# A gated residual block on eight cores: the bias rows of its first stage made in two halves, on other engines

## The chip, the cores and the metric

The kernel runs on all 8 cores of one Trainium2 chip. Each core runs the same program on inputs rolled by its own index and writes one of the eight batch rows. The metric is the device time in microseconds, which is that of the slowest core.

## What is computed

Inputs are `x` and a context, both 8 x 256 x 256. Four residual steps follow each other:

```python
x = x + tanh(g_xattn[0]) * _L0_xattn_ref(_layernorm(x), ctx, L0_xattn_W, L0_xattn_b)
x = x + tanh(g_ffn[0])   * _L0_ffn_ref(_layernorm(x), w_gate, w_up, w_down)      # quantised
x = x + tanh(g_xattn[1]) * _L1_xattn_ref(ctx, _layernorm(x), L1_xattn_W, L1_xattn_b)
x = x + tanh(g_ffn[1])   * _L1_ffn_ref(_layernorm(x), ...)                       # mixture of experts
```

The change touches the first step, whose body is

```python
W1 = W[:, :256]; W2 = W[:, 256:]
part1 = einsum('bld,ed->ble', x1, W1)
part2 = einsum('bld,ed->be', x2, W2) / x2.shape[1]
return part1 + part2[:, None, :] + b
```

So each of the eight batches has one bias row of 256 numbers, the context's sum over its 256 positions times W2, plus b. Every core needs all eight, since the quantisation of the second step takes a maximum over the whole of x. The gate weights of the second step are themselves quantised in blocks of 32 (scale, round, clip, scale back) in the same stretch of time.

## The kernel before

It is written by hand in one block, with one instruction stream per engine and semaphores between them, so an engine does its instructions strictly in the order written. SP issues the loads. `x` is kept as 16 tiles of 128 x 256, two per batch `b`; `xc` is x after the first step, up to a shift per row that is put off.

In the first stage TensorE waits for the attention weight `w0` and makes its mean over the columns (line 1258, `a_wmean`); `a_turn(b)` transposes the two tiles of a batch into PSUM, ScalarE copies them out (`x_turned`, 1007), and `a_product(b)` multiplies them with the scaled weight `w0s` (1274, eight records). VectorE makes the layer norm's statistics (`a_stats(h)`, four tiles at a time, 528 to 540), the centred and scaled weight (547 to 557), and takes each product out of PSUM with the row's scale (`a_product_in(b)`, 568). GpSimd subtracts the means from x (380) and makes the reciprocal roots (`pow_half`, 372).

The bias rows: ScalarE sums the context over positions (`context_sum(b)`, 1013, two instructions per batch, the first four batches need `ld_ctx[0]`, the others `ld_ctx[1]`). When all eight are summed, TensorE multiplies the sums with W2 (1299) and VectorE runs a chain of five dependent instructions on 8 partitions (587 to 595): add b, scale by the tanh gate with a sum, mean, high part `rbh`, low part `rbl`. TensorE then spreads each row over 128 partitions with selector matmuls (1309, 16 of them, `a_sel`). Even batches get their row from PSUM on VectorE (`a_largest(b)`, 606, then the maximum of absolute values, 610); for odd batches ScalarE copies the row out (`bias_out`, 1042), GpSimd adds it (`add_bias`, 403, `a_odd`) and VectorE takes the maximum. ScalarE makes squares with row sums of the result (`squares(b)`, 1053, `a_ss`).

The gate weights `wg` go through VectorE's block maxima and reciprocals (`weight_scale(0, wg)`, 512 to 516, `w_inv`), GpSimd's scaling (`weight(0, wg)`, 386, `w_mul`), ScalarE's rounding (`weight_round`, 1018), VectorE's clip (520), ScalarE's rounding off (`weight_integer`, 1022, `w_sub`) and VectorE's scaling back in three thirds (`gate_weight_value(h)`, 626). On GpSimd `weight(0, wg)` stands ahead of the four `add_bias`.

The stage ends with GpSimd's last reciprocal root (`rstd_of(6, 8, 3)`, 409 and 372, needs all 16 squares) and VectorE's line 646, which makes the maximum over everything. From it come the scale (639 to 653), the rounded x (`x_quant`, 658), its transposes (`f_turn`), the first gate product (1380) and the loop of split products (line 1239), on which TensorE then runs.

Of the kernel before, what the change touches and what calls it, by code (L numbers as in the profile page):

```python
# [56 lines left out]
def gated_block_kernel(nc, a, out):  # L57
    with ExitStack() as ctx:
# [39 lines left out]
        b0 = gbuf[0:NB, 5632:5888]  # L98
        rbh = over("rbh", [NB, D], "gbuf", 5888); rbl = over("rbl", [NB, D], "gbuf", 3328)
        rbs = gbuf[0:NB, 6144:6400]  # L100
# [15 lines left out]
        gates = sb("gates", [P, 4]); tg = sb("tg", [P, 4])  # L116
# [3 lines left out]
        rbm = sb("rbm", [NB, 4]); shift = sb("shift", [P, TB])  # L120
# [88 lines left out]
        a_wmean = sem("a_wmean"); a_w0 = sem("a_w0"); a_csum = sem("a_csum"); a_rbmm = sem("a_rbmm"); a_rb = sem("a_rb")  # L209
        a_sel = sem("a_sel"); a_rbB = sem("a_rbB"); a_var = sem("a_var"); a_rstd = sem("a_rstd"); a_xm = sem("a_xm")  # L210
# [78 lines left out]
        def _(sp):  # L289
# [16 lines left out]
            sp.dma_start(wg, a["L0_ffn_w_gate"]).then_inc(ld_wg, 16)  # L306
            sp.dma_start(wud[:, 0], a["L0_ffn_w_up"]).then_inc(ld_wud, 16)
# [46 lines left out]
        def _(pool):  # L354
# [41 lines left out]
            weight(0, wg)  # L396
# [101 lines left out]
        def _(dve):  # L498
# [43 lines left out]
            a_stats(0)  # L542


            dve.wait_ge(a_wmean, 1)
# [9 lines left out]
            for k in range(KD):  # L555
                nc.vector.tensor_scalar(w0s[:, k, :], w0c[:, k, :], wbar[:, k:k + 1], tg[:, 0:1], ALU.subtract, ALU.mult)
# [3 lines left out]
            a_stats(2)  # L560

            def a_product_in(b):
# [4 lines left out]
                for t in range(TB * b, TB * b + TB):  # L567
# [4 lines left out]
            a_product_in(0)  # L572

            dve.wait_ge(a_smm, 1)
            then(nc.vector.tensor_tensor(shift[:], ps[:, 5, D:D + 2 * TB].rearrange("p (t i) -> p t i", i=2)[:, :, 0], rs[:, 0:TB],
                                         ALU.mult))
            after()
            then(nc.vector.tensor_tensor(shift[:], shift[:], mv[:, 0:TB, 0], ALU.add))
# [6 lines left out]
            dve.wait_ge(ld_b0, 16)  # L585
            dve.wait_ge(a_rbmm, 1)
            then(nc.vector.scalar_tensor_tensor(b0, ps[0:NB, 5, 0:D], 1.0 / S, b0, ALU.mult, ALU.add))
            after()
            then(nc.vector.tensor_scalar(rbs, b0, tg[0:NB, 0:1], None, ALU.mult, ALU.add, accum_out=rbm[:, 0:1]))
            after()  # L590
            then(nc.vector.tensor_scalar(rbm[:, 1:3], rbm[:, 0:1].to_broadcast([NB, 2]), 1.0 / D, None, ALU.mult))
            after()
            then(nc.vector.tensor_scalar(rbh[:], rbs, rbm[:, 1:2], None, ALU.subtract))
            after()
            nc.vector.scalar_tensor_tensor(rbl[:], rbs, rbm[:, 1:2], rbh[:].bitcast(F32), ALU.subtract, ALU.subtract).then_inc(a_rb, 1)
            a_product_in(3)
            a_product_in(4)
            a_product_in(5)

            def a_largest(b):  # L600
                if b % 2 == 0:
# [3 lines left out]
                    bias = bank2(6 + i // 2)[:, i % 2, :].unsqueeze(1).to_broadcast([P, TB, D])  # L605
# [390 lines left out]
        def _(act):  # L996
# [26 lines left out]

            for b in range(4):
                x_turned(b)
            context_sum(0)
            context_sum(1)
            x_turned(4)
            x_turned(5)
# [677 lines left out]
```

## Time and profile before

| | us |
|---|---|
| median of 3 runs | 246.89 (245.65 to 246.94) |
| the profiled execution | 247.2 |
| its span on the slowest core (core 1) | 245.3 |
| spans of all cores | 238.3 to 245.3 |
| TensorE busy in the span | 200.2 (82%) |
| VectorE busy | 183.5 (75%) |
| ScalarE busy | 145.2 (59%) |
| GpSimd busy | 123.4 (50%) |

The profile follows one execution. In it PE is TensorE's matmuls, PEld its weight loads, DVE is VectorE, ACT ScalarE, POOL GpSimd, SPq the load queue's issue; L1274 is line 1274 of the kernel. In square brackets or behind the last bar stands the time for which the engine was idle before, and what ended it. A window's row has the stretch, its length, the busy time and number of instructions of PE, PEld, DVE, ACT and POOL, then TensorE's granted clock as a share of full speed, the busy share of the DMA engines and GB/s. Matmul records overlap, so a row's length is taken from the start of the first to the end of the last. An fp32 matmul leaves two records, a transpose one. A group by line and form has its busy time in us and the mean of one in ns.

### The profile page before, as it was taken

The page shows a single profiled execution, that of the slowest core. Times are in us where ns is not written, and L with a number is a line of the kernel's source. Part 1 is how long each engine was busy: PE and PEld are TensorE (multiplying, and loading weights), DVE is VectorE, ACT ScalarE, POOL GpSimd, SP SyncE. Part 2 cuts the span into 40 slices and gives each one's busy share as a digit, 9 for nine tenths or more (in the row PEclk, how much of TensorE's full clock was granted, in tenths as well). Part 3 has the DMA queues.
Part 4 walks back from the last instruction along what each step waited for, and adds up shares of the span by engine and source line. Part 5 has one row for each costly group of instructions (what it writes and reads, how often), then busy time and mean ns, then how long its engine had stood idle before and what let it go on. Part 6 is the DMA issues. An engine that isn't in the chain of part 4 may idle for free.

```text
span 245.3 us, 3265 instructions; the slowest of 8 cores (238.3 to 245.3 us)
## 1 busy us (share of the span) xinstructions
PE 200.2 (82%) x1108; PEld 169.0 (69%) x1108; DVE 183.5 (75%) x400; ACT 145.2 (59%) x261; POOL 123.4 (50%) x129
## 2 busy tenths in 40 slices
PE   0399299159999999999994158998699999989994
PEld 0388068158788887888884157777688797779994
DVE  0388389969998855799999599576467968685565
ACT  2066627825779745999999599672135540065451
POOL 5158347720354600999993399190499000363341
PEclk9999779657999999999999659999779999999999
DMA  5999551000000002000005995000000410000001
GB/s 115 311 312 235 207 146 38 1 0 0 0 3 0 0 4 86 0 0 0 3 0 159 309 322 238 3 0 1 0 3 0 120 32 0 0 0 3 1 0 43
DMA packets 7183, 16.52 MB, mean 67 GB/s; under 512 B 2264, under 2 KB 4864, under 8 KB 6656
## 3 DMA queue, kind: packets, MB, share of 16 engines
q1 hardware_dynamic: 6864, 16.32, 21.7%
q8 instruction: 8, 0.13, 0.2%
q10 hardware_dynamic: 304, 0.01, 0.1%
q14 instruction: 7, 0.06, 0.1%
HBM read 15.28 MB, written 1.05 MB: 67 GB/s over the span
## 4 chain that ended last, share of the span: by engine, by line
PE 39%; DVE 25%; ACT 13%; DMA 8%; issue 6%; POOL 5%; SPq 2%; DVEq 0%; POOLq 0%; ACTq 0%
PE ps L1239 17%; DMA ubuf<-in_ctxT 8%; DVE gbuf L743 5%; ACT ps L1163 3%; PE ps L1252 3%; PE ps L1274 2%; DVE amx L726 2%; DVE ubuf L778 2%; DVE sigbuf L737 2%; PE ps L1513 2%; ACT gbuf L1141 2%; ACT sigbuf L1137 2%; POOL rs L372 1%; ACT ubuf L1128 1%; ACT ubuf L1013 1%
## 5 line engine op out<-in xcount | busy, mean ns | idle before, releaser
L1239 PE MATMUL ps<-xqh,wTh 128*128 128x512 f32 x94 | 37.5, 399 | 0.0
L1239 PE MATMUL ps<-xql,wTh 128*128 128x512 f32 x94 | 36.7, 390 | 0.0
L1239 PE MATMUL ps<-xqh,wTl 128*128 128x512 f32 x94 | 36.6, 390 | 0.0
L434 POOL TENSOR_SCALAR gbuf<-gbuf,sg 128x512 f32<-128x512 f32 x20 | 23.4, 1192 | 15.0 <-DVE gbuf L748 15.0
L1252 PE MATMUL ps<-ones,ident 128*128 128x128 f32 x168 | 23.6, 296 | 7.5 <-DVE amx L778 7.4
L1252 PEld LDWEIGHTS ps<-ones,ident 128*128 128x128 f32 x168 | 22.2, 210 | 8.8 <-DVE amx L778 8.3
L668 DVE TENSOR_REDUCE amx<-gbuf 128x1 f32<-128x512 f32 x24 | 15.7, 681 | 6.9 <-ACT gbuf L1080 6.9
L1239 PEld LDWEIGHTS ps<-xql,wTh 128*128 128x128 f32 x94 | 17.6, 188 | 3.7
L1239 PEld LDWEIGHTS ps<-xqh,wTh 128*128 128x128 f32 x94 | 17.7, 188 | 3.4
L1239 PEld LDWEIGHTS ps<-xqh,wTl 128*128 128x128 f32 x94 | 17.7, 188 | 3.4
L991 DVE SCALAR_TENSOR_TENSOR ubuf<-ps,ubuf 128x256 f32<-128x256 f32 x32 | 13.7, 479 | 8.2 <-PE ps L1239 7.9
L372 POOL TENSOR_TENSOR gbuf<-gbuf,neghalf 128x1 f32<-128x1 f32 (+1 forms) x6 | 3.8, 637 | 28.6 <-DVE gbuf L963 22.2
L1080 ACT COPY gbuf<-ps 128x512 f32<-128x512 f32 x24 | 13.7, 586 | 7.1 <-PE ps L1239 7.1
L494 POOL TENSOR_TENSOR hidl<-ubuf,hidh 128x256 fp32r<-128x256 f32 x16 | 10.2, 640 | 14.3 <-ACT ubuf L1227 14.1
L441 POOL TENSOR_SCALAR ubuf<-ubuf,cup 128x1536 f32<-128x1536 f32 (+2 forms) x9 | 12.4, 1403 | 7.6 <-DVE cup L771 7.6
L1274 PE MATMUL ps<-gbuf,ubuf 128*128 128x256 f32 x64 | 16.2, 406 | 0.0
L778 DVE CUSTOM_DVE_ANT_0 ubuf<-ps,ubuf 128x1536 f32<-128x1536 int16 (+2 forms) x9 | 14.0, 1579 | 1.7 <-ACT ps L1163 1.6
L726 DVE TENSOR_REDUCE amx<-ubuf 128x1 f32<-128x1024 f32 x12 | 14.5, 1206 | 0.6 <-ACT ubuf L1128 0.6
L743 DVE CUSTOM_DVE_ANT_0 gbuf<-gbuf,sigbuf 128x2048 f32<-128x2048 f32 x6 | 14.4, 2408 | 0.5 <-ACT gbuf L1141 0.5
L1274 PEld LDWEIGHTS ps<-gbuf,ubuf 128*128 128x128 f32 x64 | 12.6, 204 | 2.8 <-issue 0.8
L1163 ACT ACTIVATE ps<-gbuf,magic,cup 128x1536 f32<-128x1536 f32 (+2 forms) x9 | 13.2, 1488 | 2.3 <-DVE cup L771 1.6
L386 POOL TENSOR_TENSOR ubuf<-ubuf,winv 128x1536 f32<-128x1536 f32 x2 | 5.6, 2785 | 17.4 <-DVE winv L516 17.4
(320 smaller groups left out, 562.3 us busy)
## 6 DMA issues: line engine op xcount, KB each, us to landing
xwbuf<-in_L_ffn_ff_w SPq DMA_DIRECT2D x2, 2048.0 KB, 18.8
x<-in_x SPq DMA_DIRECT2D x4, 512.0 KB, 11.8
ubuf<-in_ctxT SPq DMA_DIRECT2D x2, 1024.0 KB, 17.1
xwbuf<-in_L_ffn_q_w SPq DMA_DIRECT2D x1, 1024.0 KB, 6.7
xwbuf<-in_L_ffn_o_w SPq DMA_DIRECT2D x1, 1024.0 KB, 10.3
gbuf<-in_L_ffn_w_gate SPq DMA_DIRECT2D x1, 768.0 KB, 21.7
ubuf<-in_L_ffn_w_up SPq DMA_DIRECT2D x1, 768.0 KB, 17.7
ubuf<-in_L_ffn_w_down SPq DMA_DIRECT2D x1, 768.0 KB, 24.1
```

Source lines behind the costliest of these rows:

```text
L434: nc.gpsimd.tensor_scalar(piece, piece, sg[:, 1:2], MAGIC, ALU.mult, ALU.add).then_inc(g_rnd, 1)
L441: nc.gpsimd.tensor_scalar(ubuf[:, first:last], ubuf[:, first:last], cup[:, 0:1], MAGIC, ALU.mult, ALU.add)\
L668: nc.vector.tensor_reduce(amx[:, n:n + 1], g[:, m, CH * j:CH * j + CH], AX.X, ALU.max, apply_absolute_value=True)\
L726: nc.vector.tensor_reduce(amx[:, 24 + n:25 + n], u[:, 2 * h:2 * h + 2, CH * j:CH * j + CH], AX.XY, ALU.max)\
L743: nc.vector.tensor_tensor_reduce(g[:, m, :], g[:, m, :], low16(sig[:, m % 2, :], U16), 1.0, 0.0, ALU.mult, ALU.max, amx[:, 40 + m:41 + m]) ...
L778: nc.vector.tensor_tensor_reduce(ubuf[:, first:last], low_half(product_rounded(n), I16), low_half(ubuf[:, first:last], I16), 1.0, 0.0, ALU ...
L991: ins = nc.vector.scalar_tensor_tensor(acc[:, t, :], expert_out(e, t), nG[:, t, e:e + 1], acc[:, t, :], ALU.mult, ALU.add)
L1080: nc.scalar.copy(g[:, m, CH * j:CH * j + CH], bank(2 + n % 6)).then_inc(g_ev, 1)
L1163: nc.scalar.activation(product_rounded(n), gbuf[:, first:last], ACT.Identity, scale=cup[:, 1:2], bias=magic[:])\
L1239: ins = mm(out_, w[w_], v[v_], start=start and n == 0, stop=stop and n == 2, skip_group_check=True)
L1252: mm(ps[:, bank_, 0:P], ident[:], ones[:], start=True, stop=True, skip_group_check=True)
L1274: ins = mm(bank2(2 + b % 3)[:, t, :], xT[:, k, c0:c0 + P], w0s[:, k, :], start=(k == 0), stop=(k == KD - 1), skip_group_check=True)
```

## The change

The bias rows are made for batches 0 to 3 and 4 to 7 apart. ScalarE takes VectorE's part of the chain except the low part, and b comes in as a third matmul (one partition, scaled by 256). The gates and b are loaded into one partition, and a matmul with ones spreads the gates. On TensorE products 1 and 2 move ahead of the turns, and idle matmuls (`warm`) are put at the start, ahead of the second bias sums and between the last squares. SP waits for the gate weights before it issues the next weights. GpSimd's scaling of the gate weights is cut into thirds, at the same place. VectorE's order is new, with `weight_scale` behind six products. The shift at the end takes its mean with the other sign. The tensors' new places, semaphore names and the wait counts of the rounding are left out here.

```diff
             sp.dma_start(wg, a["L0_ffn_w_gate"]).then_inc(ld_wg, 16)
+            sp.wait_ge(ld_wg, 16)
             sp.dma_start(wud[:, 0], a["L0_ffn_w_up"]).then_inc(ld_wud, 16)
...
-            weight(0, wg)
+            for h in range(3):
+                third = slice(WBLK // 3 * h, WBLK // 3 * (h + 1))
+                wv = wg.rearrange("p g (c k) -> p (g c) k", k=BLK)[:, third]
+                pool.wait_ge(w_inv, 1)
+                nc.gpsimd.tensor_tensor(wv, wv, winv[:, 0, third].unsqueeze(2).to_broadcast([P, WBLK // 3, BLK]), ALU.mult)\
+                    .then_inc(w_mul, 1)
...
             a_stats(0)
-            dve.wait_ge(a_wmean, 1)
+            dve.wait_ge(ld_b0, 16)
+            nc.vector.tensor_scalar(b0, b0, float(S), None, ALU.mult).then_inc(a_w0, 1)
+            dve.wait_ge(tanh_sel_ready, 1)
+            nc.vector.tensor_scalar(tgS[:], tg[:, 0:1], 1.0 / S, None, ALU.mult).then_inc(a_w0, 1)
+            dve.wait_ge(a_wmean, 2)
...
             a_stats(1)
-            a_stats(2)
...
-            a_product_in(0)
-            (the shift, lines 574 to 578)
-            a_product_in(1)
-            a_stats(3)
-            dve.wait_ge(ld_wg, 16)
-            weight_scale(0, wg)
-            a_product_in(2)
-            (the chain of the bias rows, lines 585 to 595)
-            a_product_in(3)
-            a_product_in(4)
-            a_product_in(5)
+            def bias_low(h):
+                dve.wait_ge(a_rbs, 3 * h + 3)
+                nc.vector.scalar_tensor_tensor(rbl[h][:], rbs[h], rbm[h][:, 1:2], rbh[h][:].bitcast(F32), ALU.add, ALU.subtract)\
+                    .then_inc(a_rb, 1)
...
+            a_product_in(0)
+            a_product_in(1)
+            a_stats(2)
+            a_product_in(2)
+            (the shift, now with its own semaphore a_shift)
+            a_stats(3)
+            a_product_in(3)
+            bias_low(0)
+            a_product_in(4)
             a_largest(0)
+            a_largest(2)
+            a_product_in(5)
+            dve.wait_ge(ld_wg, 16)
+            weight_scale(0, wg)
+            a_largest(1)
+            a_product_in(6)
+            bias_low(1)
+            a_largest(3)
+            a_product_in(7)
             weight_clip(0, wg)
-            a_largest(2)
-            a_product_in(6)
-            a_largest(1)
-            a_product_in(7)
...
+            a_largest(4)
             gate_weight_value(0)
-            a_largest(4)
-            a_largest(3)
             a_largest(6)
...
-            act.wait_ge(ld_g, 32)
-            nc.scalar.activation(tg[:], gates[:], ACT.Tanh).then_inc(tanh_sel_ready, 1)
+            act.wait_ge(a_wmean, 1)
+            nc.scalar.activation(tg[:], ps[:, 6, 0:4], ACT.Tanh).then_inc(tanh_sel_ready, 1)
...
+            def bias_rows(h):
+                act.wait_ge(a_rbmm, h + 1)
+                act.wait_ge(a_w0, 2)
+                nc.scalar.activation(rbs[h], ps[0:HB, 5, 0:D], ACT.Copy, scale=tgS[0:HB, 0:1], accum_out=rbm[h][:, 0:1])\
+                    .then_inc(a_rbs, 1)
+                act.wait_ge(a_rbs, 3 * h + 1)
+                nc.scalar.activation(rbm[h][:, 1:3], rbm[h][:, 0:1].to_broadcast([HB, 2]), ACT.Copy, scale=-1.0 / D).then_inc(a_rbs, 1)
+                act.wait_ge(a_rbs, 3 * h + 2)
+                nc.scalar.activation(rbh[h][:], rbs[h], ACT.Identity, bias=rbm[h][:, 1:2]).then_inc(a_rbs, 1)
...
+            nc.scalar.copy(selr[:], sel8[:]).then_inc(tanh_sel_ready, 1)
+            for b in range(4):
+                x_turned(b)
+            for b in range(HB):
+                context_sum(b)
+            x_turned(4)
+            x_turned(5)
+            bias_rows(0)
+            x_turned(6)
+            x_turned(7)
+            bias_out(0)
+            bias_out(1)
+            for b in range(HB, NB):
+                context_sum(b)
+            squares(0)
+            nc.scalar.copy(x[:, 0:TB, :], xc[:, 0:TB, :])
+            bias_rows(1)
+            squares(2)
+            squares(1)
+            weight_round(0, wg)
             bias_out(2)
             bias_out(3)
+            squares(3)
+            squares(4)
             weight_integer(0, wg)
-            for b in (2, 1, 3, 4, 5, 6, 7):
+            for b in (5, 6, 7):
                 squares(b)
...
             pe.wait_ge(const_ready, 11)
+            warm(8, 7)
+            pe.wait_ge(ld_g, 32)
+            mm(ps[:, 6, 0:4], ones[0:1, :], gates[0:1, :], start=True, stop=True, skip_group_check=True).then_inc(a_wmean, 1)
+            warm(4, 7)
             pe.wait_ge(ld_w0, 16)
...
-            pe.wait_ge(a_w0, 1)
+            pe.wait_ge(a_w0, 2 + KD)
             a_product(0)
+            a_product(1)
+            a_product(2)
+            a_turn(4)
+            a_turn(5)
+            pe.wait_ge(a_w0, 3 + KD)
             (the shift sums, line 1287)
+            a_product(3)
+            def bias_sums(h):
+                pe.wait_ge(a_csum, KD * HB * (h + 1))
+                for k in range(KD):
+                    mm(ps[0:HB, 5, 0:D], csum[:, k, HB * h:HB * h + HB], w0[:, 2 + k, :], start=(k == 0), stop=False,
+                       skip_group_check=True)
+                mm(ps[0:HB, 5, 0:D], ones[0:1, 0:HB], b0, start=False, stop=True, skip_group_check=True).then_inc(a_rbmm, 1)
+            (bias_spread(h): the selector matmuls of four batches, banks 6, 7 or 0, 1)
+            pe.wait_ge(a_shift, 1)
+            bias_sums(0)
+            a_turn(6)
+            a_turn(7)
+            pe.wait_ge(tanh_sel_ready, 2)
+            bias_spread(0)
             a_product(4)
             a_product(5)
+            for done in (14, 16):
+                pe.wait_ge(a_xm, done)
+                warm(2, 5)
+            for done in (10, 12, 14):
+                pe.wait_ge(a_csum, done)
+                warm(2, 5)
+            bias_sums(1)
+            a_product(6)
+            a_product(7)
+            bias_spread(1)
...
+            pe.wait_ge(a_c0, NB)
+            for done in (4, 6, 8):
+                pe.wait_ge(a_ss, done)
+                warm(2, 2)
             pe.wait_ge(w_deq0, 1)
...
+            for done in (10, 12, 14):
+                pe.wait_ge(a_ss, done)
+                warm(2, 0)
+            pe.wait_ge(a_ss, NT)
+            warm(3, 0)
             largest(1, 1, 0, 7)
+            warm(3, 0)
```

Lines in round brackets stand for code that is told there in words.

## Rows read from the trace of the kernel before

**Rows 1.** Spans of the cores: the slowest, and one of the fastest.

```profile
core 1: 245.3 us, clock 0.917
...
core 4: 238.3 us, clock 0.950
```

**Rows 2.** Chain that ended last, core 1: start us, duration us, what.

```profile
6.29 19.51 DMA ubuf<-in_ctxT
25.82 3.31 ACT ubuf L1013 x16
29.17 1.88 PE ps L1299 x4
...
49.87 1.02 POOL rs L372
```

**Rows 3.** Windows, core 1: length, busy us of each engine, then granted clock.

```profile
42.00:48.00 6.00, 1.64 (x10) 0.95 (x8) 5.93 (x12) 5.33 (x25) 4.48 (x5) 0.81 0.01 1
48.00:54.00 6.00, 2.05 (x8) 1.68 (x9) 4.37 (x16) 2.02 (x8) 2.62 (x4) 0.50 0.00 0
54.00:60.00 6.00, 6.00 (x26) 5.00 (x25) 5.00 (x14) 2.68 (x5) 0.00 (x0) 0.55 0.00 0
```

**Rows 4.** Timeline of TensorE, core 1: start us, length us, engine, line, operation.

```profile
10.19 2.05 PE L1258 MATMUL ps<-ubuf,ones 128*128 128x256 f32 x4 [10.19 <-DMA ubuf<-in_L_xattn_WT]
12.03 3.45 PE L1245 MATMUL ps<-ident,x 128*128 128x128 f32 x16
15.32 1.91 PE L1274 MATMUL ps<-gbuf,ubuf 128*128 128x256 f32 x8
17.07 0.95 PE L1287 MATMUL ps<-w0bar,ubuf 128*128 128x2 f32 x8
17.88 1.07 PE L1245 MATMUL ps<-ident,x 128*128 128x128 f32 x8
```

**Rows 5.** Timeline of core 1, 27 to 60 us, same columns.

```profile
27.70 1.75 DVE L512 TENSOR_REDUCE wabs<-gbuf 128x48 f32<-128x1536 f32 x1 [4.11 <-DMA gbuf<-in_L_ffn_w_gate]
...
30.25 2.77 POOL L386 TENSOR_TENSOR gbuf<-gbuf,winv 128x1536 f32<-128x1536 f32 x1 [3.74 <-DVE winv L516]
...
33.45 0.47 DVE L595 SCALAR_TENSOR_TENSOR rbl<-gbuf,rbm,rbh 8x256 fp32r<-8x256 f32 x1
...
45.93 0.20 POOL L409 TENSOR_SCALAR ve<-ss 128x8 f32<-128x8 f32 x1
...
50.91 0.17 DVE L646 CUSTOM_DVE_ANT_0 amn<-amc,rs 128x16 f32<-128x16 f32 x1 [1.18 <-POOL rs L372]
...
60.01 0.47 PE L1239 MATMUL ps<-xqh,wTh 128*128 128x512 f32 x1
```

**Rows 6.** Groups by line and form, core 1, 25 to 53 us.

```profile
L610 DVE TENSOR_REDUCE amc<-sigbuf 128x2 f32<-128x512 f32 x8 | 5.2, 681 | 0.1
L568 DVE SCALAR_TENSOR_TENSOR sigbuf<-ps,rs,x 128x256 f32<-128x256 f32 x12 | 5.1, 467 | 1.4 <-PE ps L1274 1.3
...
L606 DVE TENSOR_TENSOR sigbuf<-sigbuf,ps 128x512 f32<-128x512 f32 x4 | 2.7, 679 | 0.0
L1309 PE MATMUL ps<-rbh,selr 8*128 8x256 f32 x8 | 2.1, 291 | 0.0
...
L1022 ACT ACTIVATE gbuf<-gbuf,nmagic 128x1536 f32<-128x1536 f32 x1 | 1.6, 1577 | 0.0
...
L520 DVE TENSOR_SCALAR gbuf<-gbuf 128x1536 f32<-128x1536 f32 x1 | 1.6, 1576 | 0.0
```

**Rows 7.** Line 403, core 1: ns min/median/max, first and last start.

```profile
L403 POOL TENSOR_TENSOR sigbuf<-sigbuf,gbuf x4: 1268/1427/1989, 38.5 to 44.3; 128x512 f32<-128x512 f32 x4
```

**Rows 8.** Lines 1258, 646 and 1239 on core 0, columns as rows 7.

```profile
L1258 PE MATMUL ps<-ubuf,ones x4: 634/634/767, 8.2 to 9.6; 128*128 128x256 f32 x4
...
L646 DVE CUSTOM_DVE_ANT_0 amn<-amc,rs x1: 176/176/176, 47.4 to 47.4; 128x16 f32<-128x16 f32 x1
...
L1239 PE MATMUL ps<-xqh,wTh x94: 389/389/583, 55.6 to 125.1; 128*128 128x512 f32 x94
```

More of the change, by code:

```diff
@@ L119, in gated_block_kernel @@
         wbar = sb("wbar", [P, KD]); w1bar = sb("w1bar", [P, KD]); w0bar = sb("w0bar", [P, KD, 2])
-        rbm = sb("rbm", [NB, 4]); shift = sb("shift", [P, TB])
+        rbm = [sb("rbm0", [HB, 4]), sb("rbm1", [HB, 4])]; shift = sb("shift", [P, TB])
         csum = sb("csum", [P, KD, NB])
@@ L679, in _ @@
             dve.wait_ge(a_smm, 2)
-            then(nc.vector.tensor_scalar(shift[:], shift[:], ps[:, 5, 508:509], None, ALU.add))
+            then(nc.vector.tensor_scalar(shift[:], shift[:], ps[:, 5, 508:509], None, ALU.subtract))
             after()
@@ L1289, in _ @@
             ins.then_inc(a_smm, 1)
-            for b in range(1, 4):
-                if b < 3:
-                    a_turn(2 * b + 2)
-                    a_turn(2 * b + 3)
-                a_product(b)
-            pe.wait_ge(a_csum, KD * NB)
-            pe.wait_ge(a_c0, 2)
-            for k in range(KD):
-                ins = mm(ps[0:NB, 5, 0:D], csum[:, k, :], w0[:, 2 + k, :], start=(k == 0), stop=(k == KD - 1))
-            ins.then_inc(a_rbmm, 1)
+            a_product(3)
[5 more added lines that the diff above has]
+                mm(ps[0:HB, 5, 0:D], ones[0:1, 0:HB], b0, start=False, stop=True, skip_group_check=True).then_inc(a_rbmm, 1)
@@ new lines, in bias_spread @@
+            def bias_spread(h):
+                pe.wait_ge(a_rb, h + 1)
+                for bank_, odd in (((6, 0), (7, 1)), ((0, 0), (1, 1)))[h]:
+                    for n in range(2):
+                        for part in (rbh[h], rbl[h]):
+                            ins = mm(bank2(bank_)[:, n, :], selr[0:HB, 2 * n + odd, :], part[:], start=part is rbh[h],
+                                     stop=part is rbl[h], skip_group_check=True)
+                    ins.then_inc(a_sel, 1)
+            pe.wait_ge(a_shift, 1)
@@ L1301, in _ @@
+            bias_sums(0)
[3 more added lines that the diff above has]
+            bias_spread(0)
             a_product(4)
             a_product(5)
-            pe.wait_ge(a_rb, 1)
-            pe.wait_ge(tanh_sel_ready, 2)
-            for i in range(2):
-                for bank_, odd in ((6 + i, 0), (i, 1)):
-                    for n in range(2):
-                        for part in (rbh, rbl):
-                            ins = mm(bank2(bank_)[:, n, :], selr[:, 4 * i + 2 * n + odd, :], part[:], start=part is rbh,
-                                     stop=part is rbl, skip_group_check=True)
-                    ins.then_inc(a_sel, 1)
@@ L1312, in _ @@
-            for b in range(6, NB):
-                a_product(b)
-            mm(ps[:, 5, 508:510], ones[0:1, :], rbm[0:1, 1:3], start=True, stop=True, skip_group_check=True).then_inc(a_smm, 1)
+            for done in (14, 16):
[8 more added lines that the diff above has]
+            bias_spread(1)
@@ L1316, in weight_turn @@
+            mm(ps[:, 5, 508:510], ones[0:1, :], rbm[0][0:1, 1:3], start=True, stop=True, skip_group_check=True).then_inc(a_smm, 1)
             def weight_turn(w, h, bank_):
```

68 lines of the change are left out of this document (21 added, 47 removed).

## The prediction

> **What bounds the kernel now.** I read the spans of the cores first: the time is that of the slowest core, and the profile's page is of that core [rows 1]. All steps below are made on it, core 1. Then the chain of waits: its head is one transfer of 19.51 us, the second half of the context, which lands at 25.8 us; sixteen ScalarE instructions that sum the context follow, then the bias sums on TensorE [rows 2]. So the first stage is bound by a load and then by a serial string through ScalarE, TensorE and VectorE, and the stage closes with the reciprocal root on GpSimd (line 372) and VectorE's line 646 at 50.91 us [rows 2, 5]. Third, the windows: from 48 to 60 us TensorE is granted 0.50 to 0.55 of its clock [rows 3], and its steady product loop (line 1239) begins only at 60.01 us [rows 5]. The diff does not alter the order of work of that loop and what comes behind it, so I take everything from 60.01 us to the end, 245.3 - 60.0 = 185.3 us, as it was. The question is when line 1239 begins.
>
> **Part by part: the start.** Twelve idle matmuls and a gate product are put ahead of the weight mean (line 1258). TensorE waits for the first weights until 10.19 us [rows 4], so they cost nothing. Do they make what follows faster? The four matmuls of 256 columns at 10.19 take 2.05 us, where eight take 1.91 us at 15.32 [rows 4]: the first stretch runs at half pace. On core 0 the same line also starts slow, at 634 ns each, and there the weights land at 8.2 us [rows 8]. In each of these TensorE came up to pace only after a long unbroken run of work, and the twelve idle matmuls end well before 10 us, with a gap behind them. I take no gain at the start. The bound from the other side: the mean at full pace is 2.05 - 0.95 = 1.1 us shorter, so 1.2 us at most with the transposes behind it. One-partition loads of gates and bias, the tanh read out of PSUM and the earlier cast of the selector lie in the same wait and cost nothing; behind them, two small VectorE instructions come before 10 us too.
>
> **The load.** SP now waits for the gate weights before it issues the other two weight loads. That frees bandwidth, so the context and gate weights land earlier than 25.8 and 27.7 us [rows 2, 5]. Queued behind this wait are the two FFN weights, the small parameters and the four zero stores. Even if they started at 27.7 us, the first reader comes after 60 us; covered, cost nothing. As the next steps show, neither load is last any more, so a few us of earlier landing are also worth nothing.
>
> **TensorE and the early half.** The first product still starts at 15.32 us. A product takes 17.07 - 15.32 = 1.75 us, two turns 1.07, the shift sums 17.88 - 17.07 = 0.81 [rows 4]. In the new order: three products to 20.6, turns 21.6, shift sums 22.45, fourth product 24.2, bias sums with the bias itself as a third matmul (six records of 256 columns at 1.75/8) 1.3, to 25.5. On ScalarE three dependent activations, each no dearer than a context sum (3.31/8 = 0.41 [rows 2]), to 26.75; VectorE's low part 0.47 [rows 5], to 27.2; eight spread matmuls at half of 2.1 [rows 6], to 28.25; products five and six to 30.0 and 31.75. VectorE idles twice for this and then does the fifth product's output (two of 0.47), batches 0 and 2 (each an add of 0.68 and a maximum of 0.68), and the sixth output [rows 6]: 30.0 + 0.9 + 2.7 + 0.9 = 34.5 us. Compared with before, where products five and six ended near 37 us, this is a real gain.
>
> **Where it is lost.** The next step on VectorE is the scale of the gate weights, which before ran at 27.70. It takes 30.25 - 27.70 = 2.55 us until GpSimd starts [rows 5], so it ends at 37.05. Right behind it stands the maximum of batch 1, which waits for GpSimd's bias add. GpSimd is in order: the three thirds of the weight scaling come first, and they wait for that same scale. So VectorE stops until GpSimd has done the thirds and one bias add. The thirds were never run alone; bounds are 2.77 us for the whole [rows 5] and three times the 1.27 to 1.43 us of a two-operand instruction of 512 columns [rows 7], 3.8 to 4.3 us. I take 2.9, near the row of the same operands. The bias add costs 1.27 to 1.43 [rows 7]; I take 1.4. VectorE resumes at 41.35, idle for 4.3 us, and what is queued behind it is everything: outputs of batches 6 and 7, the second low part, the clip of the weights, and the spread of the second bias half on TensorE waits too.
>
> The Trainium skill, "GPSIMD Engine Reference", section 3.1, prices a two-input elementwise instruction at about 2.6 cycles of 1.2 GHz per element, which makes an estimate of 1.1 us per third, 3.3 us for three; the sum would then be 0.4 us longer than with mine. The 2.77 us row lies under that, the 1.27 us row over it.
>
> **From 41.35 to the end of the stage.** VectorE: maximum of 1 (0.68), output of 6 (0.9), low part (0.47), maximum of 3 (0.68), output of 7 (0.9), clip 1.58, add of batch 4 (0.68) [rows 5, 6]: 5.9, to 47.25. Now a second stop: the next but one instruction (dequantising the first third) needs ScalarE's rounding off, 1.58 [rows 6], and that stands behind the two squares of batch 4, 0.82: 47.25 + 0.82 + 1.6 = 49.7. Then the third 0.68, the add of batch 6 0.68, to 51.05; four squares at 0.41, to 52.7; GpSimd's 0.20 and 1.02 [rows 2, 5] with hand-offs, to 54.0. Line 646 starts at 54.0 instead of 50.91: 3.1 us later.
>
> **Last piece.** From line 646 to line 1239 core 1 needs 60.01 - 50.91 = 9.1 us at half clock [rows 3, 5]; core 0 needs 55.6 - 47.4 = 8.2 [rows 8]. The idle matmuls gated by squares keep TensorE a little busier, but it stands idle for some 6 us while VectorE is stopped: ScalarE's second context sums run from about 28.9 to 32.2, the bias sums take 1.3 and the last two products 3.5, to 37.0, and the second spread waits for the low part at 43.4. Before, TensorE was busy for 1.64 us of 42 to 48, and the clock fell to 0.50 [rows 3]. I take 8.7. Sum: +3.1 - 0.4 = +2.7 us. The profiled execution took 247.2 us with a span of 245.3, so 249.9 for the like; against the median of 246.89 it makes **249.6 us**.
>
> **Rivals.**
> (a) *The idle matmuls hold the clock.* The Trainium skill, "TensorE: Matmul & The Clock Gate", Part 1, says that the slow clock is the default and that activity releases it; by that rule the twelve matmuls could have TensorE at pace when the weights land. In the rows: the start gains up to 1.2 us, and from 54 to 60 TensorE was busy all 6.00 us at 0.55 [rows 3], which at full clock is 3.3 us of work, 2.7 less, of which I count 2.0 as VectorE's outputs set part of the pace. Then 249.6 - 3.2 = 246.4: not slower. It decides if the clock is full in the first transposes and again after line 646. Against it: the 6 us in which TensorE has nothing.
> (b) *The weights land earlier on the slow cores.* Everything hangs on the landing at 10.19 us; core 0 has it at 8.2 [rows 4, 8]. If the some 260 tiny packets that go were what held them up: -2.0, 247.6; with (a) 244.4, faster. Against it: the same packets go out on core 0.
> (c) *No stop.* If GpSimd's add were done by the time VectorE comes to batch 1, VectorE runs from 37.05 through its 10.7 us of instructions to 47.7, line 646 about 48.3: 2.6 us earlier than before, 243.9 with the 0.4 of the last piece. For it: the reordering clearly pulls products forward. Against: the program's order on GpSimd.
> (d) *Dearer thirds*, 4.3 us: 251.0; with 9.1 us in the last piece 251.4.
>
> **How the numbers follow.** The forecast with (d) and its spread: 0.68. (a), or (b) alone: 0.17, mostly within half a per cent of before. (c), or (a) and (b) together: 0.15. A measurement here tells about 0.5%, 1.2 us, from no change: slower 0.68, same 0.17, faster 0.15. The range reaches down to (a), 246.0, and up past (d) to 252.0.
>
> **What would show it.** Right: VectorE idle for about 4 us ahead of a maximum at line 610's counterpart, ended by GpSimd; the weight thirds on GpSimd after 36 us and the bias add behind them; line 646's counterpart near 54 us on the slowest core; context sums of the second half without a wait for the load; slow clock between 44 and 58 us. Wrong: a full clock across that stretch, a VectorE without a stop, or weights landing before 9 us on every core. A change of more than 1 us behind the start of the product loop would also refute me, as I counted nothing there.

## The result and the profile after

The changed kernel takes **260.25 us** (258.56 to 261.61) beside 246.91 us of the kernel before on the same chip (245.65 to 247.87): ratio 1.0537, interval 1.0412 to 1.0662. It is slower, as forecast, but 13.3 us slower, not 2.7. The profiled execution took 258.56 us; a fifth execution, outside this median, took 258.03. Ratios and intervals in this document leave out the executions that count as slow (one half of the chip over 1% longer at a lower clock, or over 1.5% above the fastest of the same kernel), so they can differ a little from the quotient of two medians.

Two things happened, on different cores. The first view of the changed kernel is the spans of the cores with the mean granted clock; they answer to [rows 1].

```profile
core 0: 256.8 us, clock 0.844
...
core 2: 245.3 us, clock 0.937
core 3: 247.0 us, clock 0.931
core 4: 245.1 us, clock 0.937
...
core 6: 256.2 us, clock 0.859
```

Cores 2 to 5 end at 245.1 to 247.0 us, where the slowest core of before ended at 245.3. Cores 0, 1, 6 and 7 end about 10 us later. What divides them stands in the windows of the changed kernel (columns as in [rows 3]; the third number from the right is the granted clock):

```profile
core 3: us, PE busy (x) PEld busy (x) DVE busy (x) ACT busy (x) POOL busy (x), PEclk, DMA share, GB/s
...
18.00:26.00 8.00, 6.99 (x44) 5.02 (x43) 6.19 (x28) 3.12 (x8) 5.52 (x10) 1.00 0.54 166
26.00:34.00 8.00, 8.00 (x26) 6.59 (x27) 2.60 (x5) 5.15 (x24) 1.00 (x3) 0.57 0.70 236
...
42.00:54.00 12.00, 7.39 (x41) 6.82 (x42) 9.14 (x16) 9.20 (x29) 8.76 (x10) 0.72 0.01 2
54.00:60.00 6.00, 4.88 (x34) 3.93 (x33) 5.01 (x18) 2.33 (x4) 0.51 (x1) 1.00 0.00 0
...
core 6: us, PE busy (x) PEld busy (x) DVE busy (x) ACT busy (x) POOL busy (x), PEclk, DMA share, GB/s
...
18.00:26.00 8.00, 7.74 (x41) 5.28 (x39) 5.61 (x27) 2.92 (x10) 4.26 (x8) 0.81 0.43 176
...
62.00:130.00 68.00, 67.96 (x274) 56.52 (x274) 53.10 (x77) 51.00 (x66) 35.89 (x28) 0.81 0.04 8
```

From about 18 us cores 6 and 7 are granted 0.81 of TensorE's clock, and through the product loop they have 0.81 where core 3 has 1.00. On cores 0 and 1 the 0.81 begins at 31 us. It ends on all four between 177 and 193 us. What it costs is read from the loop's line (1239 before, 1259 now), grouped by core, with the columns of [rows 8]:

```profile
core 0 of [0, 1, 2, 3, 4, 5, 6, 7], span 256.8 us
...
L1259 PE MATMUL ps<-xqh,wTh x94: 431/433/662, 59.4 to 139.2; 128*128 128x512 f32 x94
...
core 3 of [0, 1, 2, 3, 4, 5, 6, 7], span 247.0 us
...
L1259 PE MATMUL ps<-xqh,wTh x94: 387/389/578, 61.7 to 131.1; 128*128 128x512 f32 x94
```

Core 0 enters the loop 2.3 us earlier than core 3 and leaves it 8.1 us later: 79.8 us against 69.4, with 433 ns per matmul against 389. So the loop alone costs 10.4 us at 0.81.

On core 3 the forecast can be walked with nothing else in the way. Its timeline, TensorE, VectorE and GpSimd, answers to [rows 4, 5]:

```profile
8.26 1.59 PE L1272 MATMUL ps<-ones,ident 128*128 128x128 f32 x8
...
9.69 1.03 PE L1282 MATMUL ps<-ubuf,ones 128*128 128x256 f32 x4
...
13.44 2.86 PE L1298 MATMUL ps<-gbuf,ubuf 128*128 128x256 f32 x12 [0.40 <-DVE gbuf L568]
...
25.27 0.47 DVE L587 SCALAR_TENSOR_TENSOR rbl<-gbuf,rbm,rbh 4x256 fp32r<-4x256 f32 x1 [1.38 <-ACT rbh L1041]
...
27.55 6.44 PE L1298 MATMUL ps<-gbuf,ubuf 128*128 128x256 f32 x16
31.37 0.88 DVE L580 SCALAR_TENSOR_TENSOR sigbuf<-ps,rs,x 128x256 f32<-128x256 f32 x2 [5.63 <-PE ps L1298]
...
35.57 1.74 DVE L521 TENSOR_REDUCE wabs<-gbuf 128x48 f32<-128x1536 f32 x1
...
38.11 3.06 POOL L404 TENSOR_TENSOR gbuf<-gbuf,winv 128x512 f32<-128x512 f32 x3 [11.12 <-DVE winv L525]
41.13 2.48 POOL L412 TENSOR_TENSOR sigbuf<-sigbuf,gbuf 128x512 f32<-128x512 f32 x2
...
42.42 0.69 DVE L600 TENSOR_REDUCE amc<-sigbuf 128x2 f32<-128x512 f32 x1 [4.40 <-POOL sigbuf L412]
...
44.33 0.38 PE L1334 MATMUL ps<-rbh,selr 4*128 4x256 f32 x1 [2.98 <-DVE rbl L587]
...
49.56 0.69 DVE L635 TENSOR_TENSOR gbuf<-gbuf,wabs 128x512 f32<-128x512 f32 x1 [1.73 <-ACT gbuf L1030]
...
54.54 0.17 DVE L654 CUSTOM_DVE_ANT_0 amn<-amc,rs 128x16 f32<-128x16 f32 x1 [1.18 <-POOL rs L376]
...
61.67 0.47 PE L1259 MATMUL ps<-xqh,wTh 128*128 128x512 f32 x1 [0.29 <-DVE wTl L534]
```

Line 1272 is an idle matmul. VectorE stops for 4.40 us ahead of the maximum of batch 1, ended by GpSimd's bias add, and for 1.73 us ahead of the dequantised third, ended by ScalarE's line 1030. Line 646's counterpart (654) comes at 54.54 (on core 0, the slowest, at 51.9), the loop at 61.67, and from there core 3 needs 247.0 - 61.67 = 185.3 us.

### The profile page after: what moved, and what is told of

The parts are those of the page before. It is cut to its first block, busy times and chain, and to the rows that moved or that the text cites. A ratio compares the mean times of both kernels' runs of the same rounds, so it can differ in the third digit from the quotient of the medians.

```text
span 256.8 us, 3454 instructions; the slowest of 8 cores (245.1 to 256.8 us)
## 1 busy us (share of the span) xinstructions
PE 228.3 (89%) x1198; PEld 195.7 (76%) x1198; DVE 181.1 (71%) x398; ACT 147.8 (58%) x269; POOL 119.9 (47%) x131
## 4 chain that ended last, share of the span: by engine, by line
PE 64%; DVE 13%; issue 8%; ACT 7%; POOL 4%; DMA 3%; DVEq 0%; POOLq 0%; ACTq 0%
PE ps L1259 35%; PE ps L1272 5%; ACT ps L1183 3%; PE ps L1298 3%; PE ps L1515 2%; PE ps L1265 2%; DVE ubuf L786 2%; PE ps L1565 2%; DMA gbuf<-skew 1%; DMA skew<-gbuf 1%; PE ps L1677 1%; PE ps L1681 1%; PE ps L1676 1%; PE ps L1388 1%; PE ps L1362 1%
## 5 line engine op out<-in xcount | busy, mean ns | idle before, releaser
L1272 PE MATMUL ps<-ones,ident 128*128 128x128 f32 x248 | 41.2, 335 | 10.4 <-DVE amx L786 6.4
L1272 PEld LDWEIGHTS ps<-ones,ident 128*128 128x128 f32 x248 | 39.2, 246 | 11.4 <-DVE amx L786 6.7
L1259 PE MATMUL ps<-xqh,wTh 128*128 128x512 f32 x94 | 41.7, 444 | 0.0
L1259 PE MATMUL ps<-xql,wTh 128*128 128x512 f32 x94 | 40.7, 433 | 0.0
L1259 PE MATMUL ps<-xqh,wTl 128*128 128x512 f32 x94 | 40.7, 433 | 0.0
L1259 PEld LDWEIGHTS ps<-xql,wTh 128*128 128x128 f32 x94 | 20.5, 218 | 4.2
L1259 PEld LDWEIGHTS ps<-xqh,wTh 128*128 128x128 f32 x94 | 20.5, 219 | 4.0 <-issue 0.2
L1259 PEld LDWEIGHTS ps<-xqh,wTl 128*128 128x128 f32 x94 | 20.6, 219 | 3.8
L1298 PE MATMUL ps<-gbuf,ubuf 128*128 128x256 f32 x64 | 15.6, 400 | 0.4 <-DVE gbuf L568 0.4
L1148 ACT ACTIVATE ubuf<-ps 128x1024 f32<-128x1024 f32 x12 | 12.4, 1035 | 3.6 <-PE ps L1259 3.6
```

The lines of the kernel that those rows point to most:

```text
L1259: ins = mm(out_, w[w_], v[v_], start=start and n == 0, stop=stop and n == 2, skip_group_check=True)
L1272: mm(ps[:, bank_, 0:P], ident[:], ones[:], start=True, stop=True, skip_group_check=True)
L1298: ins = mm(bank2(2 + b % 3)[:, t, :], xT[:, k, c0:c0 + P], w0s[:, k, :], start=(k == 0), stop=(k == KD - 1), skip_group_check=True)
```

## The experiments

Theories at the outset. **M**: the stop of VectorE and the second stop cost what the forecast said, and no more. For the granted clock of 0.81 there were three: **S**, the idle matmuls at the start bring it; **L**, the later, gated ones; **O**, the new order of the work. O was later split: **P**, products 1 and 2 placed early; **W**, the new wait of SP for the gate weights. An execution is counted as one "with 0.81" when some core's mean granted clock is under 0.885, as on the disturbed cores of the profiled execution (0.844 to 0.859); on each chip these times of a kernel lie more than 5 us above its others. The kernel before was run beside each group:

| run | executions with 0.81 | median without it | before beside it: with 0.81, median without |
|---|---|---|---|
| changed kernel, first comparison | 5 of 5 | none | 0 of 4, 246.9 |
| e1 / e2 / e3 / e4 | 5 of 6 / 3 of 6 / 1 of 4 / 0 of 4 | 251.7 / 249.2 / 250.1 / 246.7 | 0 of 7, 246.1 |
| e5 / e6 / e7 / e8 | 9 of 12 / 1 of 14 / 0 of 6 / 7 of 7 | 247.1 / 249.4 / 250.6 / none | 2 of 23, 246.7 |
| e9 / e10 / e11 / e12 | 6 of 7 / 4 of 13 / 1 of 12 / 7 of 12 | 249.5 / 248.9 / 248.5 / 245.95 | 1 of 29, 246.3 |
| e13 / e14 / e15 / e16 | 1 of 12 / 0 of 12 / 1 of 12 / 2 of 12 | 246.4 / 249.1 / 248.4 / 245.9 | 0 of 35, 245.75 |
| e17 / e18 | 7 of 7 / 7 of 7 | none / none | 5 of 11, 246.9 |

Each row of the table is one chip. They differ: the kernel before shows 0.81 in 0 of 35 executions on one and in 5 of 11 on another, so only runs of one row may be compared.

The count holds two kinds. In 11 of the executions counted, all four cores of one half of the chip (0 to 3 or 4 to 7) have means below 0.89, the lowest of them 0.802 or less, and the time is 261.1 to 269.9 us. In all others it is pairs of neighbouring cores, none with a mean under 0.822. Only the second kind was profiled, so the level of the first is not known. None of the changed kernel's 18 executions is of the first kind. All three of the kernel before that stand beside e5 to e12 are, and so are one each in e1, e2, e5 and e17, the single ones of e3 and e15, and two of e10's four.

**Idle matmuls: e1 to e4.** e1 takes all calls of `warm` out of the changed kernel, e2 only the two at the start, e3 all the others; e4 adds 13 at the start of the kernel before.

```diff
# e1, e2 (e3 keeps these two)
-            warm(8, 7)
-            warm(4, 7)
# e1, e3 (e2 keeps these): the five gated places behind products 5 and 6, the squares and the maximum
-                warm(2, 5)
...
-            warm(3, 0)
# e4, on the kernel before
             pe.wait_ge(const_ready, 11)
+            warm(8, 7)
+            pe.wait_ge(ld_g, 32)
+            warm(5, 7)
             pe.wait_ge(ld_w0, 16)
```

> The changed kernel without any of its idle matmuls; all else is kept. Theory S (the idle matmuls at the start, which bring all cores to full clock before the weights land, bring on the granted clock of 0.81) and theory L (the later idle matmuls, gated by squares and sums, do): no core at 0.81 in the product loop, which then takes 69.4 us on every core from its first to its last hi-hi matmul, and a time of 248 to 250, that is the stop of VectorE (4.4 us) is still there. Theory O (the new order, which keeps TensorE at work from 9 to 32 us, does): some cores at 0.81, the loop 79.7 us there, time 257 to 260.

> The changed kernel without the twelve idle matmuls at the start; the later ones stay. Theory S: no 0.81, product loop 69.4 us on every core, 247 to 250 us. Theories L and O: 0.81 on some cores in most runs, 257 to 260 us.

> The changed kernel with the idle matmuls at the start alone. Theory S and theory O: 0.81 on some cores, 257 to 260 us. Theory L: no 0.81, 246 to 249 us, since the start is faster by up to 1.5 us and the last piece is like before.

> The kernel before with thirteen idle matmuls at the start (eight, a wait for the gates, five) and nothing else. Theory S alone: 0.81 on some cores, product loop 79.7 us there, 255 to 258 us. Theories L and O: 0.81 no more often than before, and 245 to 247 us, since the context load that ends at 25.8 us hides a faster start.

Without any idle matmul 0.81 is there in 5 of 6 executions (262.29 median), with the start ones alone in 1 of 4, a share that O did not lead one to expect. S and L both fall, since neither group is needed. e4 is level with before: 246.66, ratio 1.0016 (0.9965 to 1.0068). In executions without 0.81 the later idle matmuls are worth something: 249.2 with them (e2), 251.7 without (e1, a single execution).

**The stop, the wait, the order: e5 to e8.** e5 is e1 with GpSimd's first two bias adds ahead of the three weight thirds; e6 takes SP's wait away; e7 gives the changed kernel TensorE's old order of products; e8 gives the kernel before the new one.

```diff
# e5, GpSimd (on e1)
+            add_bias(0)
+            add_bias(1)
             for h in range(3):
             ...
-            add_bias(0)
-            add_bias(1)
             add_bias(2)
# e6, SP
-            sp.wait_ge(ld_wg, 16)
# e7, TensorE, changed kernel (shift_sums stands for the loop over t and k)
             a_product(0)
-            a_product(1)
-            a_product(2)
+            shift_sums
             a_turn(4)
             a_turn(5)
-            shift_sums
+            a_product(1)
+            a_product(2)
             a_product(3)
# e8, TensorE, kernel before
             a_product(0)
-            shift_sums
+            a_product(1)
+            a_product(2)
             a_turn(4)
             a_turn(5)
-            a_product(1)
+            shift_sums
             a_turn(6)
             a_turn(7)
-            a_product(2)
             a_product(3)
```

> The changed kernel without its idle matmuls, and with GpSimd's first two bias adds ahead of the three weight thirds. It asks whether the stop of VectorE ahead of the maximum of batch 1 (4.40 us on core 3 of the changed kernel, ended by GpSimd's bias add) is the cost on undisturbed cores. If it is: that stop goes, the weight thirds run while VectorE goes on, and the counterpart of line 646 comes 2 to 4 us earlier than in the run without idle matmuls; undisturbed time 247 to 249 against 251.7 there. Rival: rounding on ScalarE, which needs all three thirds, becomes late and VectorE stops as long ahead of the dequantised third: 251 to 252, the idle time under another line. Neither says anything of TensorE's granted clock; 0.81 should appear about as often as in the run without idle matmuls (5 of 6), if the early products cause it.

> The changed kernel without SP's wait for the gate weights: the two FFN weight loads go out as before. Theory W, that the wait (quieter DMA, loads bunched later) lets the cores run together and brings the granted clock of 0.81: no execution with 0.81, about 247 to 250. Rival P, that the products placed back to back do it: 0.81 on some cores in nearly all executions, 258 to 262 as in the changed kernel. On undisturbed cores the second half of the context lands up to 2 us later and costs at most 1 us.

> The changed kernel with TensorE's old order of the first four products: product 0, the shift sums, two turns, then products 1 to 3. All else, the idle matmuls too, as in the changed kernel. Theory P, that 24 matmuls of 256 columns back to back at 13 us, on all cores at once, bring the granted clock of 0.81: 0.81 in few executions or none, 247 to 250. Rival W (the load wait) or N (any kernel in which all eight cores run without a gap in the first 40 us): 0.81 as often as in the changed kernel, 258 to 262. On undisturbed cores VectorE gets products 1 and 2 about 2 us later, which costs 0 to 1 us.

> The kernel before with only the new order of products on TensorE: products 0, 1 and 2 back to back, two turns, the shift sums, two turns, product 3. No idle matmuls, no load wait, bias rows as before. Theory P (the products alone bring the granted clock of 0.81): 0.81 in more than half of the executions, 255 to 262. Rival W or N (the wait, or the later order of bias rows and products, is needed): no 0.81 in any execution, 246 to 247.5.

e5 shows what the stop in M costs. The timeline of its core 3, VectorE and GpSimd:

```profile
27.13 0.88 DVE L579 SCALAR_TENSOR_TENSOR sigbuf<-ps,rs,x 128x256 f32<-128x256 f32 x2 [3.29 <-PE ps L1295]
...
33.71 0.63 DVE L599 TENSOR_REDUCE amc<-sigbuf 128x2 f32<-128x512 f32 x1
...
33.87 3.24 POOL L420 TENSOR_TENSOR gbuf<-gbuf,winv 128x512 f32<-128x512 f32 x3 [5.70 <-DVE winv L524]
...
35.03 1.17 DVE L586 SCALAR_TENSOR_TENSOR rbl<-gbuf,rbm,rbh 4x256 fp32r<-4x256 f32 x1
...
38.75 0.96 DVE L528 TENSOR_SCALAR gbuf<-gbuf 128x1536 f32<-128x1536 f32 x1 [1.17 <-ACT gbuf L1025]
...
42.75 0.69 DVE L634 TENSOR_TENSOR gbuf<-gbuf,wabs 128x512 f32<-128x512 f32 x1 [1.72 <-ACT gbuf L1029]
...
47.72 0.18 DVE L653 CUSTOM_DVE_ANT_0 amn<-amc,rs 128x16 f32<-128x16 f32 x1 [1.18 <-POOL rs L376]
```

The maximum of batch 1 (33.71) no longer waits, and the thirds run beside VectorE. But the clip now waits 1.17 us for ScalarE's rounding, which it did not do before: 1.2 of the 4.40 us come back there, as the rival said in part. And the second low part, which now runs while GpSimd does the thirds, takes 1.17 us (35.03) where it took 0.46; cores 0, 2 and 5 show the same two figures. So of the 4.40 us 2.6 are gained: from the fifth output to the line that makes `amn` VectorE takes 20.59 us on core 3 of e5 (27.13 to 47.72), 23.17 us on core 3 of the changed kernel (31.37 to 54.54).

e7 and e8 tell P from the rest. The new order alone brings 0.81 to the kernel before in 7 of 7 executions (254.7 to 258.6), all of them by pairs, where the kernel before beside it has none by pairs in 23. With the old order the changed kernel, idle matmuls, load wait and all, has it in 0 of 6: 250.56 us, ratio 1.0158 (1.0116 to 1.0201). The changed kernel itself was not run on this chip; e5, which has the new order, shows 0.81 in 9 of 12 there. The windows of e8, one core with 0.81 and one without:

```profile
core 2: us, PE busy (x) PEld busy (x) DVE busy (x) ACT busy (x) POOL busy (x), PEclk, DMA share, GB/s
13.00:18.00 5.00, 4.65 (x24) 3.87 (x23) 2.98 (x13) 2.98 (x11) 3.37 (x7) 1.00 0.97 281
20.00:26.00 6.00, 4.85 (x30) 4.13 (x28) 5.28 (x22) 5.80 (x23) 3.91 (x7) 0.81 0.95 364
60.00:130.00 70.00, 69.97 (x282) 58.17 (x282) 53.55 (x74) 51.42 (x65) 40.10 (x31) 0.81 0.04 8
...
core 4: us, PE busy (x) PEld busy (x) DVE busy (x) ACT busy (x) POOL busy (x), PEclk, DMA share, GB/s
13.00:18.00 5.00, 5.00 (x25) 4.41 (x24) 4.86 (x23) 2.78 (x11) 3.81 (x8) 1.00 1.02 279
...
60.00:130.00 70.00, 68.01 (x318) 55.93 (x316) 60.05 (x76) 59.77 (x69) 45.01 (x33) 1.00 0.04 14
```

Core 4 is as busy as core 2 from 13 to 18 us and keeps 1.00. So the core's own work does not decide alone. e6 was a surprise: with the early products but without the load wait, 0.81 in 1 of 14 (249.44, ratio 1.0107, 1.0056 to 1.0158). By P it should have been there in nearly all, so the order is not enough in every version. By W alone e8, which has no such wait, could not show it in 7 of 7.

**References and combinations: e9 to e12.** e9 is the changed kernel unaltered. e10 is e8 with e4's idle matmuls, e11 is e7 with e5's move of the adds, e12 is e6 with that move; these three have no other edit.

> The changed kernel as it is, once more, beside the next three on one chip. It settles whether the load wait counts: without it 0.81 was in 1 of 14 executions, although the early products stay. Theory WP, that on top of the early products the load wait decides: 0.81 in most executions, about 259 to 261. Rival C, that the earlier five executions came from another chip and that the start idle matmuls guard against 0.81 on this one (1 of 4 with them alone, 5 of 6 without any): 0.81 in few, 248 to 251.

> The kernel before with the early products (0.81 in 7 of 7 executions, 254.7 to 258.6) and with 13 idle matmuls at the start, which alone left it at 246.7. If the idle matmuls guard against 0.81, by raising the clock before the products begin: 0.81 in few executions or none, about 244 to 247. If they play no part: 0.81 in nearly all, 254 to 259.

> The changed kernel with TensorE's old product order (no 0.81 in 6 executions, 250.56) and with GpSimd's first two bias adds ahead of the weight thirds. The 4.40 us stop ahead of the maximum of batch 1 goes; from the fifth output to line 646's counterpart it took 23.8 us with the stop and 20.6 without (run e5), so 3.2 us less: 247.4, level with the kernel before within 0.5%. Rival: ScalarE's rounding, later by the adds, gives the stop back at the clip or the dequantised third: 249 to 250.5.

> The changed kernel without SP's load wait (249.4, 0.81 in 1 of 14 executions) and with GpSimd's first two bias adds ahead of the weight thirds: 3.2 us less by the same working, 246.2 on undisturbed cores, level with the kernel before. Rival: VectorE's earlier end brings 0.81 back or the clock falls to 0.50 at about 37 us as in run e5, earlier than the loop needs it: 248 to 250.

On one chip: the changed kernel 6 of 7, e11 with the old order 1 of 12, e12 without the load wait 7 of 12. So the old order keeps 0.81 away here too (not the moved adds, which e12 has as well), and the missing wait does not; W falls as the deciding cause. e10, 4 of 13, lies between its two theories, and without 0.81 it is 248.87 us (ratio 1.0067, 1.0015 to 1.0119): in the kernel before, the early products gain nothing even at full clock. The one execution of e9 without 0.81 took 249.46 us, the only direct figure for what the change costs without it. Without 0.81, e11 is 248.50 (ratio 1.0072, 1.0023 to 1.0121; 247.4 was expected) and e12 245.95 (0.9969, 0.9917 to 1.0021; 246.2 was expected): level with before, in the executions that escape. Beside the kernel before, the move of the adds is thus worth 1.4% with the new order (1.0107 for e6, 0.9969 for e12) and 0.9% with the old one (1.0158 for e7, 1.0072 for e11), some 3.4 and 2.1 us, each taken from two chips: the stop is the larger part of what the change costs at full clock.

**Breaking up the early products: e13 to e18.** e13 to e16 are on e12, e17 and e18 on the changed kernel. e16 is e12 and e18 the changed kernel, each unaltered, as references on the same chip; e15 has e7's edit.

```diff
# e13 and e17
             a_product(0)
             a_product(1)
-            a_product(2)
             a_turn(4)
             a_turn(5)
             ...shift sums...
+            a_product(2)
             a_product(3)
# e14
             a_product(0)
+            pe.wait_ge(a_c0, 1)
             a_product(1)
+            pe.wait_ge(a_c0, 2)
             a_product(2)
```

> Run e12 (adds first, no load wait; 0.81 in 7 of 12 executions, else 245.95) with TensorE's order product 0, product 1, two turns, the shift sums, product 2, product 3: two runs of 16 product matmuls with 1.9 us of light work between them, no idle time. Theory B, that the unbroken run of 24 brings 0.81: in few executions, 245.5 to 247 throughout. Rival Q, that it is products 1 and 2 at this time at all (beside the context sums and the loads): 0.81 in about as many as in e16.

> Run e12 with product 1 held until VectorE has put out product 0 and product 2 until it has put out product 1: gaps of about 1.3 and 1.0 us between the three. Theories B and Q both: 0.81 rarer than in e16; if it is as frequent, neither the run of 24 nor its density is the cause. Undisturbed it costs what bias sums and products 5 and 6 are later, up to 2.3 us: 246 to 248.3.

> Run e12 with the old product order. If the order is the cause whatever stands around it: 0.81 in at most 2 executions of 10. Undisturbed the old order cost about 1.1 us (250.56 against 249.43, runs e7 and e6): 247, level with the kernel before. Rival, that the order only looked decisive by chance of the chip: 0.81 as often as in e16.

> Run e12 once more, on the chip of e13 to e15, as their reference: 0.81 in 3 to 9 of 12 executions with 256 to 259 there, 244 to 248 in the others. If 0.81 is in none, this chip does not tell e13 to e15 apart.

> The changed kernel with TensorE's order product 0, product 1, two turns, the shift sums, product 2, product 3; nothing else is altered. Theory B, that the unbroken run of 24 product matmuls brings 0.81: in at most a third of the executions, otherwise 249 to 250.5. Rival Q, that products at this time bring it however they are broken up: in most, as in e18, 256 to 262.

> The changed kernel as it is, as the reference of e17 on the same chip: 0.81 in most executions (11 of 12 on two chips so far), 256 to 262, the others at about 249.5. If it is in few here, the chip decides more than the order does, and e17 tells nothing.

The chip of e13 to e16 shows 0.81 in only 2 of 12 executions of the reference, so it tells nothing of its cause. It does give prices without 0.81: e16 is 245.93 us, level with before (0.9993, 0.9962 to 1.0024), e14's gaps cost 3.2 us over it (2.3 at most were expected) and e15's old order 2.4 (1.1 expected). e17 and e18 are on the chip on which the kernel before itself has 0.81 in 5 of 11: both 7 of 7, 260.83 and 261.30 us. Breaking the run of 24 product matmuls in two does not keep 0.81 away there; theory B falls at least for such a chip. In the profiled execution of e18 all cores have it:

```profile
core 0: 256.6 us, clock 0.850
...
core 3: 258.9 us, clock 0.847
...
core 5: 260.2 us, clock 0.838
...
core 7: 258.1 us, clock 0.845
```

**What stays open.** Shown is that the order of the first products moves the share of executions with 0.81 (in the kernel before, as the only edit, 7 of 7 against 2 of 23; with the old order in versions of the changed kernel 0 of 6 and 1 of 12, with the new order on the same two chips 9 of 12 for e5 and 6 of 7 for e9), that idle matmuls aren't needed for it, and that the chip counts as much. What in the chip turns the order into 0.81 no run shows. Why e6 showed it in 1 of 14 and e12 in 7 of 12 isn't settled: the two were on different chips and differ by the two adds. Nor is it settled whether idle matmuls at the start guard against it (by pairs e3 0 of 4 and e10 2 of 13, but e9, which has them, 6 of 7). No version beat the kernel before; e12 ties with it only where 0.81 stays away.

## Why the prediction was wrong, step by step

**The failed step: the tail behind line 1239, "I take everything from 60.01 us to the end ... as it was".** It rested on the granted clock of the product loop staying at 1.00, which nothing in the diff alters directly. On the cores at 1.00 the step held: 185.3 us on core 3, 184.1 to 186.1 on the four, where the cores of before needed 183.1 to 186.0. On core 0 the same piece took 256.8 - 59.4 = 197.4 us, 12.1 more, of which 10.4 lie in the loop. Core 0 enters the loop 0.6 us earlier than core 1 of before, so this one term is the whole of the 11.5 us between the spans of the two slowest cores, and more. I had named it as what would refute me. Its cause lies in the part that I called a real gain, the products pulled forward on TensorE. Without the load wait and with the adds first they are a gain where the clock stays at 1.00 (245.93 us in e16, 248.37 with the old order in e15), but they bring 0.81 (e8), on some chips in nearly every execution. No rival had a third level of the clock: I took it only as fallen or risen.

The Trainium skill, "TensorE: Matmul & The Clock Gate", Part 1, names this level: a peak-current limit takes a whole die, four cores, to 13/16 (1.95 GHz) once three of them run dense matmuls. The level agrees (0.81 in the windows). That it takes a whole die the traces do not bear out: in the profiled execution it is cores 0, 1 and cores 6, 7, with 2 to 5 at 1.00; in e8 it is 2 and 3 alone. Whether the executions with all four cores of one half low, of which there is no trace, are such a case stays open.

**The start: no gain was forecast; there was some.** The forecast was walked on core 1 of before; core 3 stands for it here, the slowest of those at 1.00. The idle matmuls end at 9.7 us with no gap behind them, and the weight mean takes 1.03 us for four matmuls where before it took 2.05 [rows 4]. My reason for no gain, a gap behind them, was wrong. The weights also land earlier, as rival (b) had it: from issue to landing 5.0 to 7.5 us by core, in the kernel before 6.9 to 8.9. With the issue at 1.17 us that is before 9 us on every core, one of my signs of being wrong. From the view of the loads of the changed kernel, core 3 (KB each, median us to landing):

```profile
ubuf<-in_L_xattn_WT SPq DMA_DIRECT2D x1, 512.0 KB, 5.9
```

Whether the fewer small packets make that difference wasn't tried; e1 and e2 have the same loads and need up to 8.5 and 9.0 us, so it is not a steady one. Nor did the idle matmuls cost nothing, as I had it. On core 3 the weights land at about 7.1 us, but TensorE is at its idle matmuls until 9.69; it waits for the weights on no core. Without the idle matmuls at the start the weight mean starts at the landing, at 6.28 us on core 5 of e2, and takes 2.08 us. The first product starts at 13.44 us and not at 15.32, and the low part ends at 25.74 and not at 27.2. That was lost again: the clock fell at 26 us (0.57 from 26 to 34), products 5 and 6 took 6.44 us where I had 3.5, and the scale of the weights starts at 35.57, 1.1 us later than forecast. On cores 2 and 4, which kept 1.00 there, it starts at 32.95 and 32.58.

**The load.** Right: the second context sums start at 28.2 us on core 3 without a wait.

**The stop at batch 1.** Right in place, releaser and size: 4.40 us, forecast 4.3, and 4.39 or 4.40 on every core. The thirds took 3.06 us and two adds 2.48; I had 2.9 and 1.4 for one. e5 shows that the stop is GpSimd's order: with the adds first, it is gone. The estimate for the thirds from the Trainium skill, "GPSIMD Engine Reference", section 3.1, was 3.3 us; the trace lies between it and mine.

**The second stop.** Right: the dequantised third at 49.56, forecast 49.7, and line 654 at 54.54, forecast 54.0. The first date is in part luck: VectorE went on at 42.42, 1.1 us later than forecast, and then took 4.7 us up to the end of the add of batch 4, where I had 5.9; 0.6 of that is the clip, 0.94 us and not 1.58.

**The last piece.** It was sized at 8.7 us and took 7.1 on core 3, since from 54 to 60 us the clock was 1.00 and not 0.55 [rows 3]. That is rival (a)'s second half, sized there at 2.0 us, and the later idle matmuls bring it: from line 654's counterpart to the first gate product it is 5.4 us on every core without them (e1 and e3, and the kernel before), and 4.3 on core 3 with them (the changed kernel and e2). What I set against it, 6 us in which TensorE has nothing, was 2.98 us ahead of the second spread (44.33), as the last two products ended at 41.35 and not at 37.0. The 1.6 us by which I missed here outweigh the 0.5 us by which line 654 was late: the loop starts at 61.67, against a forecast of 62.7.

So for executions without 0.81 the sum came out near: 249.46 (e9), with e6 and e7 at 249.4 and 250.6, against 249.6. With misses of 1 to 2 us each way behind it, that nearness is in part luck. And it is not what the kernel does: 18 of its 19 executions in the three comparisons had 0.81.

## What to carry to other kernels

When an edit puts TensorE to work earlier on all cores at once, look at the granted clock of every core over the whole run, not only near the edit: here products moved forward at 15 us cost 10 us in a loop that begins at 60. Ahead of a wait that an in-order engine shall serve, put what is needed first (two adds, 2.48 us) before what can wait (three thirds, 3.06 us). And judge such a kernel by how many of its executions show the lower clock, with the kernel before on the same chip, as the share moves from chip to chip.

## What was not expected of the hardware

TensorE's clock has a third granted level, 0.81, beside the two of before, 1.00 and 0.50. (The 0.81 of 42 to 48 us in [rows 3] is no such level: it is the mean of a window in which the clock falls from 1.00 to 0.50 near 46 us.) It comes in pairs of cores (0 and 1, 2 and 3, 4 and 5, 6 and 7) within 0.3 us of each other in the profiled executions, starts at 17 to 19 us in most and at 31 us in one pair, and holds for some 150 us, interrupted by stretches at 0.50. The loop takes 79.8 us at 0.81 and 69.4 at 1.00, 15% more, where the clock alone would make 23%.

Idle matmuls ahead of the first load raise the clock in time for it (the weight mean 1.03 us, not 2.05, on all cores of the changed kernel and on six of e4), yet in the kernel before they bring nothing (e4, ratio 1.0016).
